# Third layer of a four-layer kernel: own tiles' steps ordered before the other tiles' additions, and GpSimd's constants split in two

**Profiler page.** How to read it: one execution, slowest core, us unless ns; L and a number is a source line. 1 busy time by engine, 2 the same in 40 slices (tenths; PEclk the granted TensorE clock), 3 DMA queues, 4 the chain that set the end, 5 groups by cost and what they waited for, 6 DMA issues and landing times.

```text
span 390.1 us, 5435 instructions; the slowest of 8 cores (380.2 to 390.1 us)
## 1 busy us (share of the span) xinstructions
PE 295.4 (76%) x1754; PEld 252.8 (65%) x1754; DVE 291.4 (75%) x651; ACT 221.6 (57%) x400; POOL 136.8 (35%) x301
## 2 busy tenths in 40 slices
PE   3600001399999898298896787998889999999996
PEld 1200001278887776277775675997879999999995
DVE  0799999977589999388975858835898866776644
ACT  2689999652646556256568335463368846464420
POOL 4367773533500454014321715561233002233200
PEclk9955555679999999789999577899699999999999
DMA  5999700059497799822684619067912086471001
GB/s 144 259 366 249 247 2 0 0 199 331 177 282 225 192 302 329 273 90 81 179 244 171 179 38 324 0 134 155 229 44 28 3 257 228 164 263 61 0 2 54
DMA packets 18796, 63.46 MB, mean 163 GB/s; under 512 B 4314, under 2 KB 5146, under 8 KB 15514
## 3 DMA queue, kind: packets, MB, share of 16 engines
q1 hardware_dynamic: 16224, 51.41, 43.3%
q0 software_dynamic: 2352, 10.65, 8.8%
q10 hardware_dynamic: 192, 1.05, 1.0%
HBM read 52.32 MB, written 10.75 MB: 162 GB/s over the span
## 4 chain that ended last, share of the span: by engine, by line
PE 53%; DVE 23%; DMA 10%; issue 5%; ACT 4%; SPq 4%; POOL 2%; POOLq 0%; DVEq 0%; ACTq 0%
PE bank L636 17%; DVE gr_junk L567 9%; PE bank L693 8%; PE bank L984 6%; DMA outputs_by_expert<-bl_out 5%; DVE unit_lo L281 4%; SPq L1884 3%; PE bank L1031 3%; PE bank L2114 3%; DMA at_raw<-in_Wv 2%; PE bank L1993 2%; DVE at_max L2295 2%; PE bank L442 2%; DMA at_K<-h_hi 2%; PE bank L2099 1%
## 5 line engine op out<-in xcount | busy, mean ns | idle before, releaser
L281 DVE TENSOR_TENSOR unit_lo<-unit_raw,unit_hi 128x1024 fp32r<-128x1024 f32 x66 | 89.8, 1403 | 5.4 <-ACT unit_hi L276 4.5
L272 ACT ACTIVATE unit_hi<-unit_raw 128x1024 fp32r<-128x1024 f32 x50 | 50.2, 1058 | 1.7 <-issue 1.7
L281 POOL TENSOR_TENSOR unit_lo<-unit_raw,unit_hi 128x1024 fp32r<-128x1024 f32 x9 | 22.2, 2463 | 71.7 <-ACT unit_hi L272 64.4
L451 PE MATMUL bank<-ident,gr_sim 128*128 128x128 f32 x16 | 3.3, 396 | 50.2 <-DVE gr_sim L589 50.2
L478 ACT ACTIVATE gr_junk<-gr_sim,gr_mid 128x512 bf16<-128x512 f32 x48 | 34.6, 722 | 3.9 <-POOL gr_mid L520 1.7
L1050 POOL CAST unit_hi<-unit_raw 128x1024 fp32r<-128x1024 f32 x13 | 16.0, 1227 | 59.4 <-PE bank L1031 36.6
L451 PEld LDWEIGHTS bank<-ident,gr_sim 128*128 128x128 f32 x16 | 3.1, 217 | 51.0 <-issue 51.0
L636 PE MATMUL bank<-ml_xT_hi,unit_hi 128*128 128x256 f32 x128 | 35.9, 281 | 0.0
L636 PE MATMUL bank<-ml_xT_hi,unit_lo 128*128 128x256 f32 x128 | 35.6, 278 | 0.0
L636 PE MATMUL bank<-ml_xT_lo,unit_hi 128*128 128x256 f32 x128 | 35.6, 278 | 0.0
L1031 PE MATMUL bank<-unit_hi,bl_hT_hi 128*128 128x512 f32 x30 | 13.9, 463 | 16.4 <-DVE bl_hT_lo L1018 16.4
(11 more groups left out here) (344 smaller groups left out, 958.9 us busy)
## 6 DMA issues: line engine op xcount, KB each, us to landing
unit_raw<-in_moe_w SPq DMA_DIRECT2D x10, 1536.0 KB, 10.1
unit_raw<-in_mlp_w SPq DMA_DIRECT2D x8, 1536.0 KB, 8.9
rows_by_expert<-bl_kept SPq DMA_DIRECT2D x1, 3840.0 KB, 28.7
bl_kept<-rows_by_expert SPq DMA_DIRECT2D x15, 256.0 KB, 5.3
outputs_by_expert<-bl_out SPq DMA_DIRECT2D x15, 256.0 KB, 3.0
at_K<-h_hi SPq DMA_DIRECT2D x8, 256.0 KB, 6.7
x<-in_x SPq DMA_DIRECT2D x4, 256.0 KB, 6.2
at_raw<-in_WqT SPq DMA_DIRECT2D x1, 1024.0 KB, 7.6
```

The lines of the kernel that those rows point to most:

```text
L272: act.activation(g["w_hi"][buffer_of(u)][:, part], raw[:, part], ACT.Copy).then_inc(ready, 1)
L281: return eng.tensor_tensor(g["w_lo"][buffer_of(u)][:, part], g["raw"][raw_of(u)][:, part], g["w_hi"][buffer_of(u)][:, part].bitcast(F32), ...
```

**Timings so far.**

| | before |
|---|---|
| median of 3 runs | 388.8 us (387.2 to 389.37) |
| profiled execution, its time | 391.89 us |
| its span on the slowest core | 390.1 us (cores 380.2 to 390.1) |
| PE, DVE, ACT, POOL busy | 76%, 75%, 57%, 35% |
| third layer to the first query projection | about 220.5 to 244.4 us of the span |

**Task.**

```python
def reference(x, ctx_512, g_xattn, g_ffn, ...):
    x = x + jnp.tanh(g_xattn[0]) * _L0_xattn_ref(ctx_512, _layernorm(x), ...)      # first layer: graph attention
    x = x + jnp.tanh(g_ffn[0]) * _L0_ffn_ref(_layernorm(x), ...)                   # second: mixture of experts
    x = x + jnp.tanh(g_xattn[1]) * _L1_xattn_ref(_layernorm(x), ctx_512, ...)      # third
    x = x + jnp.tanh(g_ffn[1]) * _L1_ffn_ref(_layernorm(x), ...)                   # fourth: attention and gated MLP
    return x

def _L1_xattn_ref(p, k_v, W_k, b_k, ln_gamma, ln_beta):      # the third layer
    kv = k_v @ W_k.T + b_k
    out = jnp.einsum('bij,bjd->bid', p, kv)
    sim = jnp.einsum('bid,bjd->bij', out, kv) * IMAGE_DIMS ** (-0.5)
    mu, var = mean and variance of sim over its last axis
    sim = (sim - mu) * jax.lax.rsqrt(var + EPS) * ln_gamma + ln_beta
    return jax.nn.softmax(sim, axis=-1)

def _L1_ffn_ref(hidden_states, ...):                         # the fourth layer begins so
    x = _rmsnorm(hidden_states, ln1_w)
    q, k, v = (x @ Wq.T), (x @ Wk.T), (x @ Wv.T), in 16 heads
    ...
```

**Change tried.** VectorE's, TensorE's and ScalarE's lists of the third layer are put in another order, and the GpSimd routine that builds constants of the attention is cut in two. The selection matrix is built where the whole was; masks and cleared tiles come behind the norms of the own tiles. No operation is added or removed.

```diff
--- before.py
+++ after.py
@@ -1595,24 +1595,24 @@
 
         rows(0)
         out(0)
+        spread_out(0)
         rows(1)
-        spread_out(0)
+        sim(0)
+        squares(0)
         out(1)
-        squares(0)
         spread_out(1)
-        sim(0)
+        sim(1)
         squares(1)
-        sim(1)
         rows(2)
+        out(2)
+        turn(pe, 0)
         rows(3)
-        out(2)
+        turn(pe, 1)
         out(3)
         spread_out(2)
         sim(2)
         spread_out(3)
-        turn(pe, 0)
         squares(2)
-        turn(pe, 1)
         squares(3)
         sim(3)
 
@@ -1632,15 +1632,15 @@
         att.value_weights_hi(act, 0, bank[:, 6:8, :])
         out(1)
         exponential(act, 0)
+        exponential(act, 1)
         features(2)
+        normalise(act, 0)
+        out(2)
+        part_hi(act, 0)
+        normalise(act, 1)
         features(3)
-        exponential(act, 1)
-        out(2)
-        normalise(act, 0)
+        part_hi(act, 1)
         out(3)
-        normalise(act, 1)
-        part_hi(act, 0)
-        part_hi(act, 1)
         exponential(act, 2)
 
     def gpsimd(pool):
@@ -1659,9 +1659,10 @@
 
         root(0)
         root(1)
-        g["at_constants"](pool, step)
+        g["at_selection"](pool, step)
         norm(0)
         norm(1)
+        g["at_constants"](pool, step)
         root(2)
         root(3)
         g["at_clear"](pool, step)
@@ -1712,31 +1713,31 @@
         first = guard(0)
         add(1, 0)
         add(1, 1)
+        multiplied(0)
         second = guard(1)
         add(2, 0)
-        multiplied(0)
+        variance(0, first)
         add(2, 1)
-        add(3, 0)
-        variance(0, first)
+        scaled(0)
+        maximum(0)
         multiplied(1)
-        add(3, 1)
-        scaled(0)
         variance(1, second)
-        maximum(0)
+        mixed(dve, 0)
         scaled(1)
-        mixed(dve, 0)
         maximum(1)
         norm(dve, 0)
         mixed(dve, 1)
         norm(dve, 1)
+        add(3, 0)
+        add(3, 1)
         third = guard(2)
+        part_lo(dve, 0)
+        fourth = guard(3)
         multiplied(2)
-        fourth = guard(3)
+        part_lo(dve, 1)
         variance(2, third)
         multiplied(3)
-        part_lo(dve, 0)
         variance(3, fourth)
-        part_lo(dve, 1)
         scaled(2)
         maximum(2)
         scaled(3)
@@ -1929,13 +1930,15 @@
                 last = pool.memset(flat.rearrange("p (b h c) -> p b h c", h=2, c=2 * UC)[:, :, h, UC * h + RK], 1.0)
         last.then_inc(v_0, 1)
 
-    def constants(pool, step):
+    def selection(pool, step):
         step(pool.memset(sel[:], 0.0))
         for h in range(2):
             for row, cols in ((UC * h, OC), (UC * h + OC, RK)):
                 at = sel[:, OC * h:OC * h + cols]
                 step(pool.affine_select(out=at, in_=at, compare_op=ALU.not_equal, fill=1.0, base=-row,
                                         pattern=[[-1, cols]], channel_multiplier=1))
+
+    def constants(pool, step):
 
         g["moe"].y_ps.wait(pool, T * SHARED)
         for turned, sign in ((0, 1), (1, -1)):
@@ -1948,7 +1951,7 @@
         step(pool.memset(ml["m_rows"][:], 0.0))
         pool.tensor_copy(ident_r, ident[:]).then_inc(cst, 1)
 
-    g["at_clear"], g["at_constants"] = clear_values, constants
+    g["at_clear"], g["at_constants"], g["at_selection"] = clear_values, constants, selection
 
     def gpsimd(pool):
         step = linked(pool, g["pool_chain"])
```

**Outcome.** Slower: a run takes 1.7% more time than it did.

The changed kernel takes 396.06 us (median of 4 runs, 392.83 to 418.23) against 389.09 us for the kernel before (median of 4, 387.2 to 389.81). The ratio is 1.0173, 95% interval 1.011 to 1.0237: slower. (One run of the four had a lower clock on a whole die; the ratios leave such runs out.) The profiled execution took 396.14 us, and its slowest core spans 394.4 us.

What follows compares the result with a forecast made beforehand. Bound: a relay of four engines, with queries waiting for the second low part and TensorE's list. Added work 4.0 us plus later turn 0.5 us gives 4.5 us; 388.8 + 4.5 = 393.3 us, range 390.2 to 397.0.

Steps and rivals of the forecast that it cites:

- the lower clock: TensorE before the queries: clock at 0.50; a product 1.87 us instead of 1.03, a similarity 2.05 instead of 1.02.
- What bounds the stretch: Third layer, first transposes to queries: four-engine relay; queries wait for the second low part and everything before them on TensorE.
- VectorE's place behind a multiplication: VectorE's second low part stands behind a multiplication that needs the last tile's spread; no size of its own.
- Work behind the second turn: TensorE before the queries: last product, tile 2's spread and similarity, last spread added; 3.1 to 4.9 us, middle 4.0.
- The later turn: Second own tile's turn on TensorE: at its old time or 0.5 us later; 0.5 us put into the sum.
- The constants: GpSimd's masks no longer stand before the first own norm; almost nothing gained, as the second own tile decides.
- 0.74 us of VectorE: Moving tile 3's additions back frees 0.74 us; the second own product starts about 1 us or more later.
- It passes on: TensorE is full from 246 us on, so the 4.5 us delay of the queries reaches the kernel's time: 393.3 us.

Runs made afterwards that it cites:

- second half of the order undone: Changed kernel with tile 3's additions, the other tiles' products and both turns back in their old places; 392.93 us against 391.52 us, ratio 1.0106.
- this half alone: Kernel before with tile 3's additions behind the own norms and the turns ahead of the other tiles' products; median 403.16 us, too scattered for a ratio.
- new order of the first steps: Kernel before with tile 0's spread, similarity and square ahead of the second own tile's product on TensorE, VectorE to match; 393.46 us, ratio 1.0124.

**Why the prediction was right, and where steps of it missed.**

The forecast was 393.3 us (390.2 to 397.0) and slower with a chance of 0.80; measured were 396.06 us and a ratio of 1.0173 (1.011 to 1.0237). The main cause is the order of the instructions on TensorE: the last tile's product, two spreads and one more similarity were put between the second own tile's transposes and the first query projection, where only the last similarity had stood. Counted from each core's first product and averaged over the eight cores, that projection starts at 24.00 us instead of 19.38. With only this second half of the order undone in the changed kernel it starts at 19.77 us; with this half alone in the kernel before it starts at 24.12 us. The mechanism held; that the size held as well (4.5 us forecast, 4.62 us at the first query) is in part luck: at the full clock the added pieces took less than forecast, and the lower clock, half of whose cost the forecast had put in, came in full on most cores and made up for it.

- **What bounds the stretch.** The prediction said: a relay of small steps, and the queries wait for whatever stands before them in TensorE's list. That held. Making VectorE's second low part ready 1.6 us earlier in the changed kernel moved the first query from 24.00 to 24.26 us, so the data was not what it waited for. In the kernel before it was: the low part was done at 19.33 us and the query came at 19.38. The prediction had named VectorE's place behind a multiplication beside TensorE's list as part of the cost; it costs nothing of its own. Of VectorE's steps only the last tile's multiplication shows, with a wait of 0.53 us of TensorE on the slowest core. The Trainium skill says, in "TensorE: Matmul & The Clock Gate", section "Step-by-step: what each phase is for", that matmuls stay in program order and only weight loads are pulled ahead. The trace agrees: on the slowest core of the changed kernel the low part is done at 245.38 us, the last similarity starts at 246.42, and the first query follows only at 246.96.
- **Work behind the second turn.** Forecast as 3.1 us at the full clock to 4.9 at the low one, 4.0 in the middle. From the second turn to the first query the mean was 2.23 us before and 6.12 after: 3.89 us more. At the full clock the pieces were overpriced: from the last product to the first square they took only 2.29 us (core 4 of the changed kernel with VectorE's additions of tile 3 alone put back ahead of the norms), and the mean distance in that kernel was 2.36 us above the one before. A similarity follows a spread after 0.22 us and not 0.5 us; start-to-start distances price a chain of matmuls, and the busy time of one overstates it. The other 1.5 us go with the clock: the last product took 2.07 us on the slowest core of the changed kernel and 1.15 us with the additions put back. Within the changed kernel, core 0, where it took 1.16 us, needed 4.77 us from the second turn to the first query, and the other seven needed 5.78 to 6.67. The prediction had read the lower clock from one core of the kernel before; three of the eight had the full clock there.
- **The later turn.** Forecast as 0 to 0.5 us, too little; the mean start of the second turn went from 17.15 to 17.87 us, 0.72 us. Of this 0.39 us lies ahead of the second own norm, and 0.33 us between the norm and the turn: GpSimd's operation took 0.99 us instead of 0.55 beside VectorE's late additions, and the rows of tile 3 wait for those additions and stand ahead of the turn. The prediction set 0.74 us of VectorE against the delay for moving them; the two take 0.74 us each, and with the second half of the order alone the second own norm came only 0.19 us earlier (14.96 instead of 15.15 us).
- **The constants.** "Almost nothing", said the prediction, because the second own norm began 0.34 us after GpSimd was free. For the split alone this holds: the first query came 0.6 us earlier, the first score 0.2 us, and the ratio was 1.002 (0.9973 to 1.0067). In the new order of the first steps it is wrong: without the split both own norms queue behind the constants and the first query is at 21.29 us, with it at 19.77 (in the mean of the cores of one execution each). The two parts of the change are not independent; only together do the new first steps cost as little as 0.4 us.
- **"It passes on."** This step was too simple. Of 4.62 us at the first query 1.06 us was given back by the first score. Part of this is TensorE's clock: in the four microseconds from the first query the granted clock was 0.81 in the mean of the cores before (1.00 on three, 0.68 to 0.71 on five) and 1.00 on every core after, and the projections took 20.47 us from first to last instead of 21.03. The changed kernel comes to the queries from denser work (5.47 us busy of 6 on the slowest core, against 4.25 of 6 on that of the kernel before), but that this is why the clock is up is not shown: core 4 of the kernel before had 4.16 busy of 6 and then 1.00, core 7 4.16 and then 0.71. So 0.56 us is accounted for by the projections; where the other 0.5 us went was not settled.
- **The size for the whole kernel.** The stretches up to the first score account for 3.56 us, 0.9% of 389 us. The measured ratio's interval means 4.3 to 9.2 us. The excess is not behind the first score in the mean of the profiled cores (117.97 us before, 117.87 after). The time is that of the slowest core, and which one that is varies: the third layer starts at 209.6 to 220.5 us, depending on the core, in the profile before and at 210.4 to 220.5 us in the one after, and 4 runs of each kernel sample this thinly. More runs of the kernel before, made beside the experiments, had medians of 389.79 us (19 runs) and 391.52 us (13 runs), 6.3 and 4.5 us under the changed kernel's 396.06. Averaging each run's spans over its eight cores and taking the median of the runs gives 386.4 us for the changed kernel against 382.1 and 383.6 us, 4.3 and 2.8 us more, which is about what the stretches show. So the core that ends last lost more than the average core did in the runs compared; why is not settled.

**What to carry to other kernels.**

An engine that runs its list in order pays for everything that stands before the next important instruction, not only for what that instruction needs: "own work first, the rest behind" gains only if the rest also stands behind the consumer of the own work. Before such a reordering, mark the consumer in each engine's list and count what lies between the last own step and it. Filler belongs in the waits ahead of the last own step: here the last tile's product ran in those waits before, and the new order left a wait of 3.7 us there and put the last tile's work between the last own step and its consumer, where it delays everything. The wait itself comes from ScalarE's list: the third tile's features now stand behind the second own tile's exponential (core 6: exponential at 235.44 us, features at 236.16, product at 236.79), where they stood ahead of it. No run put this back alone.

**What the hardware showed.**

- GpSimd's power of one column (128x1) took 0.55 us in the kernel before and 0.99 us in the changed one, where VectorE runs two additions of 128x512 with both inputs in SBUF at the same time; with the additions put back ahead it took 0.55 us again (core 4: 228.67 us). The Trainium skill, "SBUF — State Buffer", section "SBUF: two separate sides", says that the two engines share a port pair as an exclusive lock, and that a VectorE operation with two SBUF inputs, if it starts first, takes it for the whole instruction against a GpSimd operation that reads SBUF. The trace is in line with this: on core 6 the GpSimd operation starts 0.16 us after the first addition (0.74 us) and ends 0.41 us after it.
- TensorE's granted clock fell to its lower level (0.50, which is 1.2 of 2.4 GHz) in this stretch on all eight cores of the changed kernel, each time in or just behind the wait of 3.7 us ahead of the third tile's product. On core 6 it was 1.00 while TensorE was busy for 0.12 us of 3.70, 0.50 in the next window with 5.80 us busy of 6.60, and 1.00 again behind it. The last tile's product took 2.07 us there. With the additions put back the same wait stands (3.79 us, core 4), but the level was back at 1.00 when the last tile's product came, and it took 1.15 us.
- In the kernel before, the clock differed from core to core in the same stretch: over the six microseconds before the first query it was 1.00 on three cores, 0.91 and 0.92 on two and 0.62 to 0.64 on three. The stretch from the second own norm to the first query took 3.79 or 3.80 us on the first five and 4.95 or 4.96 us on the last three.
